# A written-out order for the first items of a graph-attention kernel, with identity multiplications on TensorE

**Profile.** How to read it: one execution, slowest core, us unless ns; L and a number is a source line. 1 busy time by engine, 2 the same in 40 slices (tenths; PEclk the granted TensorE clock), 3 DMA queues, 4 the chain that set the end, 5 groups by cost and what they waited for, 6 DMA issues and landing times.

```text
span 1303.2 us, 23032 instructions
## 1 busy us (share of the span) xinstructions
PE 1238.5 (95%) x7873; PEld 1122.6 (86%) x7873; DVE 1108.3 (85%) x3325; ACT 916.9 (70%) x1754; POOL 655.4 (50%) x538
## 2 busy tenths in 40 slices
PE   0599999999999999999999999999999999999995
PEld 0499999989898999999889999998989999999994
DVE  4788888899998878889999788889999887888764
ACT  2577777777787677668876776677778767766761
POOL 1225345546663554456556535544666455345546
PEclk9999999999999999999999999999999999999998
DMA  6211111012211000111230000001321100000111
GB/s 230 73 25 25 29 46 26 9 42 86 85 42 33 9 10 9 17 34 50 65 106 25 10 17 9 9 10 41 98 74 41 34 9 9 11 16 9 34 58 48
DMA packets 53088, 52.58 MB, mean 40 GB/s; under 512 B 9416, under 2 KB 45292, under 8 KB 52972
## 3 DMA queue, kind: packets, MB, share of 16 engines
q1 hardware_dynamic: 52972, 51.12, 13.9%
HBM read 42.62 MB, written 8.49 MB: 39 GB/s over the span
## 4 chain that ended last, share of the span: by engine, by line
PE 77%; DVE 17%; ACT 2%; issue 2%; DMA 1%; POOL 0%; SPq 0%; POOLq 0%; DVEq 0%
PE acc L748 34%; PE hbank L733 33%; PE acc L760 5%; DVE hid_lo L465 3%; PE util L771 3%; DVE xs L551 2%; PE util L780 1%; DVE xs L538 1%; DVE st L452 1%; DVE ve L447 1%; DVE st L545 1%; DVE st L482 1%; DMA xout<-in_L_gnn_W_dram 1%; DVE mv L445 1%; DVE sc L524 1%
## 5 line engine op out<-in xcount | busy, mean ns | idle before, releaser
L748 PE MATMUL acc<-w2hi,hid_hi 128*128 128x256 f32 x1536 | 446.1, 290 | 0.0
L630 ACT ACTIVATE hbank<-hbank,vec 128x512 f32<-128x512 f32 x384 | 253.6, 660 | 268.7 <-PE hbank L733 264.2
L748 PE MATMUL acc<-w2hi,hid_lo 128*128 128x256 f32 x1536 | 434.7, 283 | 0.0
L748 PE MATMUL acc<-w2lo,hid_hi 128*128 128x256 f32 x1536 | 434.4, 283 | 0.0
L354 POOL TENSOR_TENSOR rstd<-ve,halfs 128x4 f32<-128x4 f32 x112 | 120.5, 1076 | 507.1 <-DVE ve L447 502.1
L733 PE MATMUL hbank<-ht_hi,w1hi 128*128 128x512 f32 x768 | 311.6, 406 | 0.9 <-DVE ht_lo L556 0.9
L733 PE MATMUL hbank<-ht_lo,w1hi 128*128 128x512 f32 x768 | 302.7, 394 | 0.0
L748 PEld LDWEIGHTS acc<-w2hi,hid_hi 128*128 128x128 f32 x1536 | 293.6, 191 | 10.6
L748 PEld LDWEIGHTS acc<-w2lo,hid_hi 128*128 128x128 f32 x1536 | 293.6, 191 | 9.0
L733 PE MATMUL hbank<-ht_hi,w1lo 128*128 128x512 f32 x768 | 301.0, 392 | 0.0
L748 PEld LDWEIGHTS acc<-w2hi,hid_lo 128*128 128x128 f32 x1536 | 293.4, 191 | 0.0
(11 more groups left out here) (64 smaller groups left out, 1736.2 us busy)
## 6 DMA issues: line engine op xcount, KB each, us to landing
sj_bc<-sj_dram SPq DMA_DIRECT2D x48, 256.0 KB, 3.9
xres<-in_x_dram SPq DMA_DIRECT2D x16, 512.0 KB, 5.7
out_dram<-xout SPq DMA_DIRECT2D x32, 256.0 KB, 4.4
xraw<-in_x_dram SPq DMA_DIRECT2D x14, 512.0 KB, 4.3
xout<-in_L_gnn_W_dram SPq DMA_DIRECT2D x10, 512.0 KB, 5.1
adji<-in_adj_dram SPq DMA_DIRECT2D x16, 256.0 KB, 2.8
hb<-in_x_dram SPq DMA_DIRECT2D x2, 512.0 KB, 11.0
attn_rows<-in_L_gnn_attn_w_dram SPq DMA_DIRECT2D x1, 768.0 KB, 5.2
```

Source lines behind the costliest of these rows:

```text
L630: act.activation(hbank[k % HB][:], hbank[k % HB][:], ACT.Gelu, bias=b1c(i.l, c)).then_inc(gelu_n, 1)
L748: mm = pe.matmul(to, v[:, k % HID, of_g], w[:, i.l, c], start=c == 0 and n == 0 and g % HG == 0, stop=c == C - 1 and n == 2, skip_group_ch ...
```

**Starting point.**

| what | value |
| --- | --- |
| median of 3 runs | 1304.12 us (1303.55 to 1304.81) |
| profiled execution | 1305.02 us, span 1303.2 us |
| TensorE (PE) busy | 1238.5 us, 95% |
| VectorE (DVE) busy | 1108.3 us, 85% |
| ScalarE (ACT) busy | 916.9 us, 70% |
| GpSimd (POOL) busy | 655.4 us, 50% |
| the chain of waits | TensorE 77%, VectorE 17%, ScalarE 2% |
| mean granted TensorE clock | 0.996 |

**Reference program.**

```python
h = relu(layernorm(x))                 # input
mask = adj + eye > 0
for l in range(3):
    si = h @ attn_w[l, :d]
    sj = h @ attn_w[l, d:]
    scores = leaky(si[:, :, None] + sj[:, None, :] + attn_b[l], 0.2)
    attn = softmax(where(mask, scores, -inf))
    y = layernorm(h + attn @ h, g1[l], beta1[l])
    ff = gelu(y @ W1[l] + b1[l]) @ W2[l] + b2[l]
    h = layernorm(y + ff, g2[l], beta2[l])
out = x + h
```

**Modification.** The slots from s = -6 to 0 are written out by hand on every engine, and the loops start at s = 1. In the written-out part each engine's steps stand in a new order. Item 0's s_j is spread over the partitions by four TensorE transposes of a broadcast column into PSUM (sj_rows), and masked reads it there; items from 1 on go through DRAM as before. The layer-0 rows of attn_w are loaded ahead of the small vectors and those of the later layers after item 1's adjacency. One item's input goes to a staging place of its own, where it was two. Three of item 0's waits for four pieces become waits for each piece. keep_warm(n) issues n multiplications of the 128x128 identity by itself into a PSUM bank that nothing reads.

```diff
-EARLY = 2
+EARLY = 1
...
-        b2_rows = xs[:, 1, 0:L]
+        b2_rows = hb[:, 1, 0:L]
...
             def load_sj(i):
-                sp.wait_ge(sj_sent, 16 * (i.q + 1))
-                wait(sp, mask_n, i.q)
+                sp.wait_ge(sj_sent, 16 * i.q)
+                sp.wait_ge(mask_n, i.q)
...
             load_xraw(item(0))
+            load_attn_rows(True)
             load_small()
             load_adj(item(0))
             load_xraw(item(1))
-            load_b2_rows()
             load_weights(0)
             load_weights(1)
+            load_b2_rows()
             load_ln1_rows()
-            load_xraw(item(2))
             load_weights(2)
             load_weights(3)
+            load_xraw(item(2))
+            load_adj(item(1))
             load_ln2_rows()
-            for s in range(-6, ITEMS + 3):
+            load_attn_rows(False)
+            load_weights(4)
+            send_sj(item(1))
+            load_sj(item(1))
+            load_adj(item(2))
+            load_weights(5)
+            load_adj(item(3))
+            load_xraw(item(3))
+            send_sj(item(2))
+            load_sj(item(2))
+            for s in range(0, ITEMS + 3):
                 slot(s)
...
+            i0, i1, i2, i3 = (item(q) for q in range(0, 4))
+            make_rstd("0", i0.g)
+            make_rstd("0", i1.g)
+            make_rstd("1", i0.q)
+            make_rstd("0", i2.g)
+            bias_rows()
+            h_gamma(i0, 0)
+            h_gamma(i0, 1)
...
             def j_dots(i):
-                wait_x(dve, i)
-                wait(dve, sj_sent, 16 * i.q)
+                if i.q > 0:
+                    wait_x(dve, i)
                 if i.q == 0:
                     dve.wait_ge(attn_in, 16 * 2)
-                for g in range(GG):
+                elif i.q == 1:
+                    dve.wait_ge(sj_n, 1)
+                else:
+                    dve.wait_ge(sj_sent, 16 * (i.q - 1))
+                if i.q == BATCH:
+                    dve.wait_ge(attn_rest_in, 16)
+                for g in range(GG):
+                    if i.q == 0:
+                        dve.wait_ge(x0_n, g + 1)
...
             def masked(i):
                 dve.wait_ge(pen_n, i.g + 1)
                 wait(dve, et_n, i.q)
-                dve.wait_ge(sj_in, 16 * (i.q + 1))
-                dve.tensor_tensor(sc[:], pen[:, i.g % PENS], sj_bc[:].rearrange("p j g -> p g j"),
-                                  ALU.min).then_inc(mask_n, 1)
+                if i.q == 0:
+                    dve.wait_ge(sj_n, 1)
+                    row = util[:].rearrange("p (g j) -> p g j", g=GG)
+                else:
+                    dve.wait_ge(sj_in, 16 * i.q)
+                    row = sj_bc[:].rearrange("p j g -> p g j")
+                dve.tensor_tensor(sc[:], pen[:, i.g % PENS], row, ALU.min).then_inc(mask_n, 1)
...
+            i0, i1, i2, i3 = (item(q) for q in range(0, 4))
+            input_moments(i0)
+            input_shift(i0)
+            penalty(i0)
+            turn_vectors()
+            j_dots(i0)
+            input_moments(i1)
+            masked(i0)
+            i_dots(i0)
+            add_bias(i0)
+            input_shift(i1)
+            split_weights(0)
+            minus_max(i0)
+            split_weights(1)
+            j_dots(i1)
+            i_dots(i1)
+            add_bias(i1)
+            attend(i0, 0)
+            attend(i0, 1)
+            penalty(i1)
+            moments1(i0)
+            masked(i1)
+            norm1(i0)
+            split_weights(2)
+            h_low(i0, 0)
+            minus_max(i1)
+            penalty(i2)
+            h_low(i0, 1)
+            input_moments(i2)
+            split_weights(3)
+            input_shift(i2)
+            attend(i1, 0)
+            low(i0, 0)
+            attend(i1, 1)
+            low(i0, 1)
...
-            for s in range(-6, ITEMS + 3):
+            for s in range(1, ITEMS + 3):
                 slot(s)
...
+            i0, i1, i2, i3 = (item(q) for q in range(0, 4))
+            first_x(i0)
+            round_weights(0)
+            round_weights(1)
+            leaky(i0)
+            first_x(i1)
+            exps(i0)
+            et_out(i0)
+            round_weights(2)
+            round_weights(3)
+            leaky(i1)
+            h_high(i0, 0)
+            round_weights(4)
+            h_high(i0, 1)
+            exps(i1)
+            et_out(i1)
+            gelu_high(i0, 0)
...
+            def keep_warm(n):
+                for _ in range(n):
+                    pe.matmul(hbank[HB - 1][:, 0:P], ident[:], ident[:], start=True, stop=True)
...
+            def sj_rows(i):
+                pe.wait_ge(dotj_n, i.q + 1)
+                pe.wait_ge(vec_ready, 1)
+                for g in range(GG):
+                    mm = pe.transpose(util[:, g * P:(g + 1) * P], dots[:, 1, g:g + 1].to_broadcast([P, P]), ident[:])
+                mm.then_inc(sj_n, 1)
...
+            i0, i1, i2 = (item(q) for q in range(0, 3))
+            sj_rows(i0)
+            keep_warm(20)
+            e_turn(i0)
+            aggregate(i0, 0)
+            aggregate(i0, 1)
+            keep_warm(22)
+            z1_turn(i0, 0)
+            keep_warm(8)
+            z1_turn(i0, 1)
+            keep_warm(6)
+            ffn1(i0, 0)
+            e_turn(i1)
+            ffn1(i0, 1)
+            aggregate(i1, 0)
+            aggregate(i1, 1)
+            ffn1(i0, 2)
...
-            for s in range(-6, ITEMS + 3):
+            for s in range(1, ITEMS + 3):
                 slot(s)
```

More of the change, by code:

```diff
@@ L142, in build @@
         attn_in = sem("attn_in")
+        attn_rest_in = sem("attn_rest_in")
+        b2_in = sem("b2_in")
         ln1_in = sem("ln1_in")
@@ L160, in build @@
         agg_n = sem("agg_n")
+        sj_n = sem("sj_n")
         sj_sent = sem("sj_sent")
@@ L257, in load_small, with load_attn_rows @@
                     rows += n
-                sp.dma_start(attn_rows[:], attn_w.rearrange("l (t d) -> l t d", t=2).partition_broadcast(P)).then_inc(attn_in, 16)
-                sp.dma_start(attn_bias[:], attn_b.partition_broadcast(P)).then_inc(attn_in, 16)
+            def load_attn_rows(first):
+                rows = attn_w.rearrange("l (t d) -> l t d", t=2)
+                if first:
+                    sp.dma_start(attn_rows[:, 0:1], rows[0:1].partition_broadcast(P)).then_inc(attn_in, 16)
+                    sp.dma_start(attn_bias[:], attn_b.partition_broadcast(P)).then_inc(attn_in, 16)
+                else:
+                    sp.dma_start(attn_rows[:, 1:L], rows[1:L].partition_broadcast(P)).then_inc(attn_rest_in, 16)
             def load_b2_rows():
-                sp.dma_start(b2_rows, b2.partition_broadcast(P)).then_inc(ln1_in, 16)
+                sp.dma_start(b2_rows, b2.partition_broadcast(P)).then_inc(b2_in, 16)
             def load_ln1_rows():
@@ L289, in send_sj @@
                 sp.wait_ge(dotj_n, i.q + 1)
-                wait(sp, sj_in, 16 * (i.q - 1))
+                wait(sp, sj_in, 16 * (i.q - 2))
                 sp.dma_start(sj_dram[i.q % 2], dots[:, 1]).then_inc(sj_sent, 16)
             def load_sj(i):
-                sp.wait_ge(sj_sent, 16 * (i.q + 1))
-                wait(sp, mask_n, i.q)
+                sp.wait_ge(sj_sent, 16 * i.q)
+                sp.wait_ge(mask_n, i.q)
                 sp.dma_start(sj_bc[:].rearrange("p j g -> p (j g)"),
@@ L300, in slot @@
                 t, o, d, p = item(s - 1), item(s - 2), item(s + 3), item(s + 4)
-                if p and p.l == 0 and s > -2:
+                if p and p.l == 0:
                     load_xraw(p)
-                if 4 <= s + 5 < len(halves):
+                if 6 <= s + 5 < len(halves):
                     load_weights(s + 5)
@@ L314, in slot @@
                     sp.dma_start(xres[:], group(x, t.g)).then_inc(xres_in, 16)
-                if p and p.l == 0 and s != -4:
+                if p and p.l == 0:
                     load_adj(p)
@@ L354, in make_rstd, with bias_rows @@
                 pool.tensor_tensor(rstd[n][:], ve[n][:], halfs[:], ALU.pow).then_inc(rstd_n[n], 1)
+            def bias_rows():
+                pool.wait_ge(ln1_in, 16 * 2)
+                pool.wait_ge(b2_in, 16)
+                pool.tensor_tensor(ln1_rows[:, 1], ln1_rows[:, 1], b2_rows, ALU.add).then_inc(ln1_ready, 1)
             def rows_of(t, l):
@@ L363, in h_gamma @@
                     pool.wait_ge(ln1_ready, 1)
-                if i.q < 2 and h == 0:
+                if i.q < EARLY and h == 0:
                     pool.wait_ge(x0_n, GG * (i.q + 2))
@@ L424, in slot @@
                     h_gamma(b, 1)
-                if s == -3:
-                    pool.wait_ge(ln1_in, 16 * 3)
-                    pool.tensor_tensor(ln1_rows[:, 1], ln1_rows[:, 1], b2_rows, ALU.add).then_inc(ln1_ready, 1)
-            for s in range(-6, ITEMS + 3):
+            i0, i1, i2, i3 = (item(q) for q in range(0, 4))
[6 more added lines that the diff above has]
+            h_gamma(i0, 1)
+            h_beta(i0, 0)
```

(106 more changed lines are left out.)

**After the run.**

| | before | after |
| --- | --- | --- |
| median of 4 runs | 1303.84 us (1302.84 to 1304.81) | 1286.12 us (1285.57 to 1287.03) |
| profiled execution | 1305.02 us, span 1303.2 us | 1285.57 us, span 1283.8 us |
| TensorE busy | 1238.5 us, 95% | 1250.3 us, 97% |

TensorE is busy 12 us longer in a shorter span; the 56 identity multiplications, 112 instructions in the trace, lie among that.

A forecast was written before the change was run, and what follows sets the result against it. TensorE was taken to set the time from about 60 us to the tail. Gains of 9, 5.5, about 2 and as much again, about 18 us, less some 3, left about 15: predicted 1289.5 us, range 1284 to 1296.

The forecast's parts named there:

- first_x, which writes the normalised input, ahead of the weight roundings: Item 0's first_x on ScalarE, starting at 17.58 us behind the weight roundings, goes ahead of them, for about 9 us.
- s_j by transposes instead of a DRAM trip: Item 0's s_j: DRAM takes 3.70 and 3.44 us, four TensorE transposes an estimated 1.1 to 1.5, saving about 5.5.
- Matmuls at the faster pace: Identity multiplications keep TensorE's faster pace: about 2 us in the first dense FFN matmuls, as much in the aggregation.
- 3 us taken back: Some 3 us off the gain for more VectorE work ahead of item 0's norm1; FFN would start near 40 us.
- The wait it named: Ahead of item 0's norm1, item 1's masking still waits for an s_j trip through DRAM queued behind item 0's loads.
- The holes in the FFN: Late s_j of item 1 delays item 0's norm1; holes in the first two items' FFN give 1308 us; slower 0.03.
- its sum before the 3 us: The gains at the start of the kernel added together, about 18 us, before some 3 are taken back.
- Nothing later gives it back: After item 0 ends about 15 us earlier, the gain lasts to the end, since TensorE stays full.

**Why the prediction was right in its direction and range, and three microseconds short.**

The main cause: TensorE sets the time from the first FFN on and is busy 398.8 and 398.6 of 400 us between 200 and 600 us in the two kernels, so the kernel ends earlier by what the first FFN starts earlier. Dense FFN work began at 36.05 us instead of 54.94, item 1's FFN at 62.61 instead of 82.50, and the span fell by 19.4 us (medians: 1303.84 to 1286.12). In six more kernels with parts of the change put back or put in alone, the span followed the start of item 1's FFN to 0.6 us. The part that carries most is the row of s_j made by four transposes on TensorE: with that row alone sent through DRAM again, the changed kernel took 1297.3 us, 11.2 us more.

- **first_x, which writes the normalised input, ahead of the weight roundings: 9 us.** It started 9.5 us earlier, 0.5 of them because item 0's input landed earlier in that execution, so the size of the stage was right. The reason was half the story: with the rounding put ahead of it again, first_x was only 3.1 us later and the kernel 1.5 us slower, because in the changed kernel the weight half is in at about 10.2 us instead of 16.6. The new order of the loads carries most of that: put back alone, the old order brought the half in at 14.3 us, and the kernel took 2.6 us more.
- **s_j by transposes instead of a DRAM trip, 5.5 us.** The transposes took 1.11 us, and between the end of the dot products and masking 5.4 us went, as forecast. But the price of the trip is no constant. Put alone into the kernel before, the transposes gained 4.2 us; taken alone out of the changed kernel, they cost 11.2, since the earlier trip stands among the weight loads (12.8 us instead of 7.3), nothing on VectorE covers it, and TensorE, idle meanwhile, runs the aggregation 1.8 us longer.
- **Matmuls at the faster pace, about 2 us in the FFN and as much in the aggregation.** This term was too large. The aggregation did fall from 3.78 to 1.99 us, but from its start to norm1, the first layer norm, it took 8.5 us instead of 8.1, as norm1 stood behind item 1's wait for s_j. From the start of dense FFN work to item 1's FFN 1.0 us went. Without the identity multiplications the kernel was only 2.1 us slower, half of the 4.
- **3 us taken back, FFN near 40 us.** This is the step that was mis-sized. The wait it named was there: item 1's masking waited 2.09 us for its s_j, and norm1 started 2.0 us after its rstd, the reciprocal standard deviation, was ready. The holes in the FFN were not: TensorE waited 0.6 us between 34 and 70 us. And two gains were not in the sum: first_x to the end of the dot products shrank by 3.3 us, as VectorE's list no longer puts item 1's moments and a weight split between them, and norm1 to the FFN by 2.3 us, with waits for each piece and faster transposes. Against them stand 1.3 us from masking to adding s_i, whose dot products are now on the chain, and 0.6 after it. The FFN started at 36.05, 18.9 us earlier instead of 15. That the forecast came within 3.4 us, and that its sum before the 3 us, about 18, lies so near, is luck in part: gains that it lacked stand against pace that it had too much of.
- **Nothing later gives it back.** This held: 19.9 us at item 1's FFN, 19.4 at the end.

The parts do not add up to the whole. Undone one at a time they cost 2.1 us (identity multiplications), 1.5 (first_x), 2.6 (loads) and 11.2 (s_j), and that these come to 17.4, near the 17.7 gained, is chance: undone together they cost 21.9 and left the kernel 4.0 us slower than it began. In that kernel VectorE waited 10.86 us for the row of s_j with nothing else to do, and the sync engine stood 9.9 us before item 2's input, which shares a staging place with item 0's, so that weight loads fell right ahead of the s_j trip. How much of the 4.0 us belongs to the lists and how much to the queue is not shown, and what the lists of each engine are worth apart from these four parts is open.

**What to carry to other kernels.**

In a kernel that one engine fills from start to end, look at what starts that engine, and price a change there by when its dense work begins. A small transfer through DRAM is dear in a burst of loads: brought forward into one, the trip here took 12.8 us instead of 7.3. So a move between partitions at the start is better done on an idle TensorE, where it took 1.11 us, and work of the waiting engine should stand behind the wait only when the wait is gone. Price a part both ways, alone and undone, before calling it the gain.

**What the hardware showed that was not expected.**

The granted clock in the profile can read 1.00 where the matmuls show otherwise. TensorE in the kernel before, by stretch:

```profile
57.00:58.00 1.00, 1.00 (x4) 1.00 0.08 2
```

The 512-column matmuls there are 0.43 us apart, the pace of 1.2 GHz, as the kernel without identity multiplications shows with a granted 0.50. That kernel's aggregation took 3.64 us with a granted 1.00, near the 3.78 us that it took at a granted 0.50 in the kernel that sends item 0's s_j through DRAM. The Trainium skill's page "TensorE: Matmul & The Clock Gate" warns under "Seeing it yourself" that clock events in a trace have been seen to be unreliable; here the spacing of the matmuls is what counts.

The same rstd on GpSimd took 1.01 us in the changed kernel, with VectorE idle beside it, and 1.82 us with the rounding put first, where item 1's masking, which reads two inputs in SBUF, ran at the same time. Without the identity multiplications it took 1.87 us beside the masking, and with the old order of the loads 1.01 us beside an idle VectorE. The Trainium skill's page "SBUF — State Buffer" says under "SBUF: two separate sides" that a VectorE instruction with two SBUF inputs and a GpSimd instruction that reads SBUF lock each other out; the four times agree with it. With the rounding first it took back 0.8 us of what that kernel gained by not waiting for s_j.
